# Top-k attention: scaling of the chosen probabilities moved from VectorE to ScalarE, and TensorE's order within a tile changed

## The edit

VectorE stops after the reciprocal. ScalarE applies the token mask to the inverse sums and then scales each head's 64 columns by its own inverse sum. ScalarE now copies the keys before it copies the turned probabilities, and the query after the context. TensorE issues the turn of the next tokens, the keys and the film's bias row ahead of turning the probabilities.

```diff
--- before.py
+++ after.py
@@ -1714,7 +1714,8 @@
     xt_full, xt_laid, q_full, q_laid, k_full, k_laid = (sem(n) for n in ("xT_full", "xT_laid", "q_full", "q_laid", "k_full", "k_laid"))
     s_full, s_laid, s_masked, v_full, v_laid = (sem(n) for n in ("scores", "scores_laid", "masked", "v_full", "v_laid"))
     tk = sem("top", 16 * TILES)
-    e_done, sel_done, n_step, a_done = sem("exp"), sem("selected"), sem("norm_step", 3 * TILES), sem("attn")
+    e_done, sel_done, n_step, a_done = sem("exp"), sem("selected"), sem("norm_step", 2 * TILES), sem("attn")
+    r_done = sem("recip_masked")
     a_full, a_laid, c_full, cT_laid, f_full, f_laid = (sem(n) for n in ("attnT_full", "attnT_laid", "cT_full", "cT_laid", "film_full", "film_laid"))
     xs_step, xs_done = sem("xs_step"), sem("xs_done")
 
@@ -1987,12 +1988,8 @@
         V.scalar_tensor_tensor(flat(EX[:, s, :, :]), flat(W2[:, s, :, :]), TAKEN, flat(EX[:, s, :, :]), ALU.is_equal, ALU.mult).then_inc(sel_done.sem, 1)
         e.wait_ge(sel_done.sem, sel_done.at(t + 1))
         V.tensor_reduce(sums[:, s, :], EX[:, s, :, :], AX.X, ALU.add).then_inc(n_step.sem, 1)
-        e.wait_ge(n_step.sem, n_step.at(3 * t + 1))
+        e.wait_ge(n_step.sem, n_step.at(2 * t + 1))
         V.reciprocal(rec[:, s, :], sums[:, s, :]).then_inc(n_step.sem, 1)
-        e.wait_ge(n_step.sem, n_step.at(3 * t + 2))
-        V.tensor_scalar(rec[:, s, :], rec[:, s, :], tmask[:, t:t + 1] if isinstance(t, int) else tmask[:, bass.ts(t, 1)], None, ALU.mult).then_inc(n_step.sem, 1)
-        e.wait_ge(n_step.sem, n_step.at(3 * t + 3))
-        V.tensor_tensor(EX[:, s, :, :], EX[:, s, :, :], rec[:, s, :].unsqueeze(2).to_broadcast([P, H, CTX]), ALU.mult).then_inc(a_done.sem, 1)
 
     def dve(e):
         V = nc.vector
@@ -2082,6 +2079,8 @@
             last = nc.scalar.activation(kbd[:, s, :, h, :], ps[:, 2, 0:P].rearrange("p (b j) -> p b j", b=2), ACT.Copy,
                                         scale=head_of[:, h:h + 1])
         last.then_inc(k_laid.sem, 1)
+
+    def act_query(e, t, s):
         e.wait_ge(q_full.sem, q_full.at(t + 1))
         nc.scalar.copy(qT[:, s, :], ps[:, 1, 0:P]).then_inc(q_laid.sem, 1)
 
@@ -2091,6 +2090,15 @@
         e.wait_ge(b_rstd.sem, b_rstd.at(t + 1))
         e.nop(nofuse=True)
         nc.scalar.activation(XS[:, t, :], k.xn[:, s, 0, :], ACT.Copy, scale=k.rstd[:, 1, s:s + 1]).then_inc(b_out.sem, 1)
+
+    def act_scale(e, t, s):
+
+        e.wait_ge(n_step.sem, n_step.at(2 * t + 2))
+        nc.scalar.activation(rec[:, s, :], rec[:, s, :], ACT.Copy, scale=tmask[:, t:t + 1] if isinstance(t, int) else tmask[:, bass.ts(t, 1)]).then_inc(r_done.sem, 1)
+        e.wait_ge(r_done.sem, r_done.at(t + 1))
+        for h in range(H):
+            last = nc.scalar.activation(EX[:, s, h, :], EX[:, s, h, :], ACT.Copy, scale=rec[:, s, h:h + 1])
+        last.then_inc(a_done.sem, 1)
 
     def act_scores(e, t, s):
         e.wait_ge(s_full.sem, s_full.at(t + 1))
@@ -2107,11 +2115,14 @@
         e.wait_ge(v_full.sem, v_full.at(t + 1))
         nc.scalar.copy(vs[0:CTX, s, :, :].rearrange("p b d -> p (b d)"), ps[0:CTX, 4, 0:2 * D]).then_inc(v_laid.sem, 1)
         if film:
-            e.wait_ge(a_full.sem, a_full.at(t))
-            nc.scalar.copy(aT[0:CTX, o, :], ps[0:CTX, 5, 0:P]).then_inc(a_laid.sem, 1)
+            act_scale(e, t - 1, o)
         if more(t, 2):
             e.wait_ge(xt_full.sem, xt_full.at(t + 3))
             nc.scalar.copy(k.xnT[:, s, 0:P], ps[:, 0, 0:P]).then_inc(xt_laid.sem, 1)
+            act_keys(e, t + 2, s)
+        if film:
+            e.wait_ge(a_full.sem, a_full.at(t))
+            nc.scalar.copy(aT[0:CTX, o, :], ps[0:CTX, 5, 0:P]).then_inc(a_laid.sem, 1)
         e.wait_ge(nm_done.sem, nm_done.at(t + 1))
         for h in range(H):
             last = nc.scalar.activation(EX[:, s, h, :], W[:, s, h, :], ACT.Exp, bias=nm[:, s, h:h + 1], scale=SCALE)
@@ -2120,7 +2131,7 @@
             e.wait_ge(c_full.sem, c_full.at(t))
             nc.scalar.copy(cT[:, o, :], ps[:, 6, 0:P]).then_inc(cT_laid.sem, 1)
         if more(t, 2):
-            act_keys(e, t + 2, s)
+            act_query(e, t + 2, s)
         if more(t, 3):
             act_norm_u(e, t + 3, o)
         if film:
@@ -2134,6 +2145,7 @@
         nc.scalar.copy(FO[:, t, :], ps[:, 7, 2 * D:4 * D]).then_inc(f_laid.sem, 1)
 
     def act_last_film(e, t, s):
+        act_scale(e, t, s)
         e.wait_ge(a_full.sem, a_full.at(t + 1))
         nc.scalar.copy(aT[0:CTX, s, :], ps[0:CTX, 5, 0:P]).then_inc(a_laid.sem, 1)
         e.wait_ge(c_full.sem, c_full.at(t + 1))
@@ -2151,6 +2163,7 @@
             e.wait_ge(xt_full.sem, xt_full.at(t + 1))
             nc.scalar.copy(k.xnT[:, t, 0:P], ps[:, 0, 0:P]).then_inc(xt_laid.sem, 1)
             act_keys(e, t, t)
+            act_query(e, t, t)
         act_norm_u(e, 2, 0)
         act_scores(e, 0, 0)
         pipelined_tiles(e, lambda t, s: act_step(e, t, s), tail=4)
@@ -2219,9 +2232,11 @@
             last = T.matmul(ps[:, 6, b * SEQ:(b + 1) * SEQ], vs[0:CTX, s, b, :], aT[0:CTX, s, b * SEQ:(b + 1) * SEQ], start=True, stop=True)
         last.then_inc(c_full.sem, 1)
 
-    def pe_film(e, t, s):
+    def pe_film_bias(e, t):
         e.wait_ge(f_laid.sem, f_laid.at(t))
         T.matmul(ps[:, 7, :], k.ones, bf[0:1, :], start=True, stop=False)
+
+    def pe_film(e, t, s):
         e.wait_ge(cT_laid.sem, cT_laid.at(t + 1))
         T.matmul(ps[:, 7, :], cT[:, s, :], wf, start=False, stop=True).then_inc(f_full.sem, 1)
 
@@ -2237,12 +2252,12 @@
         for b in range(2):
             last = T.matmul(ps[0:CTX, 4, b * D:(b + 1) * D], cg[:, s, b * CTX:(b + 1) * CTX], wv, start=True, stop=True)
         last.then_inc(v_full.sem, 1)
-        if film:
-            pe_attn(e, t - 1, o)
         if more(t, 2):
             pe_turn(e, t + 2, s)
             pe_keys(e, t + 2, s)
         if film:
+            pe_film_bias(e, t - 1)
+            pe_attn(e, t - 1, o)
             pe_context(e, t - 1, o)
         if more(t, 2):
             pe_query(e, t + 2, s)
@@ -2263,6 +2278,7 @@
             pe_query(e, t, t)
         pe_scores(e, 0, 0)
         pipelined_tiles(e, lambda t, s: pe_step(e, t, s), tail=4)
+        pe_film_bias(e, TILES - 1)
         pe_attn(e, TILES - 1, 1)
         pe_context(e, TILES - 1, 1)
         pe_film(e, TILES - 1, 1)
```

## The computation

```python
B, T, DT = (64, 64, 128)      # as this program calls it
H, DH, K_TOP = 4, 32, 32
scores = jnp.einsum('bthd,bghd->bhtg', Q, K) / np.sqrt(DH)
scores = jnp.where(vision_mask[:, None, None, :], scores, -jnp.inf)
topv, topi = jax.lax.top_k(scores, K_TOP)
probs = jax.nn.softmax(topv, axis=-1)
attn = jnp.zeros_like(scores).at[bi, hi, ti, topi].set(probs)
attn_mean = attn.mean(axis=1)
c_t = jnp.einsum('btg,bgd->btd', attn_mean, V) * text_mask[..., None]
scale_in, shift_in = jnp.split(c_t @ W_film_in + b_film_in, 2, axis=-1)
scale_out, shift_out = jnp.split(c_t @ W_film_out + b_film_out, 2, axis=-1)
```

## Where the time went without the edit

| | |
|---|---|
| time, median of 3 runs | 1579.25 us (1576.89 to 1580.93) |
| the profiled execution: its own time, its span | 1579.89 us, 1577.5 us |
| busy over the span: TensorE, VectorE, ScalarE, GpSimd | 89%, 71%, 56%, 44% |
| first and last scaling of the probabilities on VectorE (32 times) | begin at 514.4 and 774.3 us |
| one tile on VectorE, first maximum to first maximum, in the middle of the stage | 8.15 us (696.12 to 704.27) |
| the convolution's long run of matmuls begins | 784.80 us |

### One profiled run, no edit

One profiled execution on the slowest core, in us unless ns is written; L12 is line 12 of the kernel. 1 busy time (PEld: TensorE's weight loads), 2 busy tenths in 40 slices (PEclk: granted clock), 3 DMA queues, 4 the chain that ended last, 5 costly groups with the idle time before them and its releaser, 6 DMA issues.

```text
span 1577.5 us, 50076 instructions
## 1 busy us (share of the span) xinstructions
PE 1409.0 (89%) x17765; PEld 1083.2 (69%) x17765; DVE 1112.9 (71%) x4634; ACT 886.9 (56%) x1860; POOL 688.6 (44%) x1335
## 2 busy tenths in 40 slices
PE   6999999998776788888879779997999999999998
PEld 5888888887655444445466546666777777778886
DVE  6878777985142899999937744434889989866664
ACT  5566665665424455555303245554588888865553
POOL 4556554576433686666226411102434334333331
PEclk9999999999765687788659989998999999999999
DMA  7040000000545400000020010000000000000000
GB/s 173 2 118 0 0 0 2 6 14 25 167 141 140 90 17 12 0 0 0 2 65 0 1 35 0 0 0 2 2 3 0 0 2 3 2 9 7 7 15 21
DMA packets 66609, 42.77 MB, mean 27 GB/s; under 512 B 24589, under 2 KB 62954, under 8 KB 66346
## 3 DMA queue, kind: packets, MB, share of 16 engines
q1 hardware_dynamic: 64426, 36.78, 9.3%
q0 software_dynamic: 2048, 4.20, 0.9%
HBM read 28.38 MB, written 12.58 MB: 26 GB/s over the span
## 4 chain that ended last, share of the span: by engine, by line
PE 39%; DVE 19%; issue 7%; ACT 5%; POOL 2%; DMA 2%; DVEq 1%; SPq 0%; POOLq 0%; ACTq 0%
DVE arena L1939 5%; PE ps L769 4%; DVE arena L1933 4%; PE ps L778 4%; PE ps L2642 3%; PE ps L2649 3%; PE ps L2723 3%; PE ps L2636 2%; PE ps L2281 2%; PE ps L2692 2%; PE ps L2703 2%; PE ps L2795 2%; PE ps L2711 2%; PE ps L2764 1%; PE ps L2304 1%
## 5 line engine op out<-in xcount | busy, mean ns | idle before, releaser
L3155 POOL TENSOR_TENSOR arena<-arena 128x512 f32<-128x512 f32 x64 | 67.9, 1061 | 112.6 <-DVE arena L3079 112.6
L2401 DVE TENSOR_SCALAR_CACHE_REDUCE thr_hits<-thr_abs,thr_candidate 128x512 bf16<-128x512 f32 (+1 forms) x248 | 101.7, 475 | 0.0
L1939 DVE MATCH_REPLACE8 arena<-arena 128x64 f32<-128x64 f32 x512 | 101.5, 207 | 0.1
L2642 PE MATMUL ps<-arena,toeplitz 96*128 96x128 f32 x512 | 71.9, 284 | 9.4 <-ACT arena L2874 4.0
L1933 DVE MAX8 arena<-arena 128x8 f32<-128x64 f32 x512 | 75.8, 209 | 6.2 <-POOL arena L1819 5.5
L533 DVE TENSOR_REDUCE arena<-ps 128x16 f32<-128x1024 f32 x32 | 39.1, 1222 | 53.3 <-PE ps L354 53.3
L662 POOL TENSOR_TENSOR ln_veps<-ln_mv,eps 128x4 f32<-128x4 f32 x32 | 9.1, 286 | 154.5 <-DVE ln_mv L656 154.5
L2211 PE MATMUL ps<-ident,arena 128*64 128x128 f32 x256 | 43.7, 327 | 36.4 <-DVE arena L1995 36.3
L611 POOL TENSOR_TENSOR arena<-arena 128x1024 f32<-128x1024 f32 x32 | 61.4, 1919 | 32.7 <-DVE arena L552 32.7
L778 PEld LDWEIGHTS ps<-arena,toeplitz 128*128 128x128 f32 x512 | 63.5, 192 | 16.0 <-issue 13.3
L2642 PEld LDWEIGHTS ps<-arena,toeplitz 96*128 96x128 f32 x512 | 63.6, 195 | 15.1 <-ACT arena L2874 12.5
(11 more groups left out here) (451 smaller groups left out, 4281.2 us busy)
## 6 DMA issues: line engine op xcount, KB each, us to landing
arena<-L_ffn_packed SPq DMA_DIRECT2D x48, 128.5 KB, 2.2
toeplitz<-ssm_toeplitz_scratch SPq DMA_DIRECT2D x2, 2048.0 KB, 17.8
f_rows<-arena SPq DMA_DIRECT2D x2, 1536.0 KB, 10.1
arena<-f_rows SPq DMA_DIRECT2D x12, 256.0 KB, 3.0
f_outs<-arena SPq DMA_DIRECT2D x12, 256.0 KB, 2.2
ssm_toeplitz_scratch<-ssm_padded_kernel SPq DMA_DIRECT2D x1, 2048.0 KB, 11.8
out<-x_res SPq DMA_DIRECT2D x8, 256.0 KB, 2.3
arena<-ctx SPq DMA_DIRECT2D x2, 768.0 KB, 6.2
```

The lines of the kernel that those rows point to most:

```text
L1939: ins = V.match_replace(W2[:, s, h, :], m8[:, r, h, :], src[:, s, h, :], TAKEN)
L2401: ins = V.tensor_scalar(self.hits[:, j, at:at + n], self.abs[:, at:at + n], self.cand[:, c:c + 1].bitcast(F32), 0.0, ALU.is_ge, ALU.add, a ...
L2642: last = T_.matmul(ps[:, 0, c * P:(c + 1) * P], weights[phase].k[0:DC, c * P:(c + 1) * P], cg[0:DC, s, :], start=True, stop=True)
L3155: G_.tensor_tensor(probs, probs, rc[:, s, :].unsqueeze(2).to_broadcast([P, heads, CTX]), ALU.mult).then_inc(s_prob.sem, 1)
```

## Measured

The edit cost 1.0% of the run time.

The changed kernel takes 1595.52 us (median; 1593.02 to 1602.26) against 1579.25 us: 1.0105 times the time of before, with a 95% interval of 1.0087 to 1.0124. It is 16 us slower, where 22 us faster were forecast; the profiled execution took 1595.98 us, its span is 1593.5 us.

What follows compares the result with a forecast made beforehand. VectorE was taken to set the pace, busy 38.16 of 40 us. Saving 23 us there plus 2 us at the stage's end, less 3 us for the loop, gave 22 us: 1557 us, range 1548 to 1576.

Steps and rivals of the forecast that it cites:

- VectorE's saving: In each tile, VectorE loses the masking and the 128x256 product: 0.76 us in about 30 tiles, 23 us.
- ScalarE's added work: Per tile on ScalarE: four 128x64 products, a small one and a wait, some 1.7 us, making 6.2 against VectorE's 7.4.
- The step that failed: Bias, turn and keys fill TensorE's gap, so the higher clock (2.4 GHz) is expected for most of the stage.
- TensorE's empty 2 us: No matmul on TensorE at 694 to 696 us, waiting for the chosen probabilities; its clock then falls from 1.00 to 0.50.
- the 3 us for the loop: Loss set against the gains for tiles where the loop through ScalarE and TensorE is the longer one: 3 us.
- The other side: Clock stays low: turning and film, 4 us, loop with ScalarE's 6.2, some 9 us a tile, about 1603 us; chance 0.12 slower.
- The end of the stage: At the stage's end, the bias leaves the path and ScalarE's slower scaling is on it: about 2 us gained.

## Afterwards

### Why the prediction was wrong

**Main cause.** With the probabilities scaled on ScalarE, VectorE no longer paces the stage; TensorE and ScalarE do, in one loop, and that loop is paced by TensorE's clock. A tile takes it 6.44 us at full clock and 10.54 us at half clock, against 8.15 us before and about 7.4 us that VectorE now needs. The reason is the chain of each tile: VectorE waits for ScalarE's exponentials, these stand behind the copy of the turned probabilities, and that copy waits for TensorE. The granted clock was at half for most of the stage: 0.63 on average between 600 and 760 us, 0.81 before, with low stretches of 27 us where they had lasted 10. So 18 tiles came through in 160 us instead of 20. That the clock is the cause, and not the work that ScalarE took over, was shown by adding work: with one useless 128x128 product more in each tile, and nothing taken away, a tile at full clock was as long as without it (6.47 against 6.44 us), the clock was 0.87 on average, 22 tiles came through, and the kernel took 1561.88 us. The forecast had been 1557 us, for a clock that stays up.

**VectorE's saving was right.** The forecast took 0.76 us a tile from VectorE, 23 us in all. After the change the next tile's first maximum follows the reciprocal at once. But VectorE then waited 36.2 us, in 20 tiles, for ScalarE's exponentials, which come behind the scaling and the turned copy in ScalarE's order.

**ScalarE's added work was sized about right.** The four products take 1.06 us and the masked inverse sums 0.30 us; with waits 1.7 us had been estimated. That it stands in line with TensorE's products was said, and tiles in which that loop is the longer one were priced at 3 us in all; VectorE's waits came to 36.2 us. With the scaling moved and the order left as it was, TensorE waited 1.75 to 1.83 us in each tile and the kernel took 1671.51 us; so the price of the place is high, and the new order hides most of it.

**The step that failed was the clock.** The forecast held that the fall of the clock came from TensorE's empty 2 us, and that filling them with bias, turn and keys would keep the full clock for most of the stage; the 3 us for the loop hung on that. The gap was filled, and the clock fell all the same: at 646, 676.5 and 690.5 us, with no break longer than 0.44 us since it had last risen. One wait was taken as the only cause because it stood ahead of a fall before. The trace of before already had such a wait without a fall behind it: in the window below TensorE was busy 0.02 of 2 us (the number behind the window's length), its clock was 1.00 (the third number from the end), and it fell only at 697 us, behind the next such wait.

```profile
686.00:688.00 2.00, 0.02 (x1) 0.03 (x1) 1.74 (x7) 0.17 (x1) 1.69 (x5) 1.00 0.00 0
```

The Trainium skill, in "TensorE: Matmul & The Clock Gate", section "A second HAM failure mode: psum-queue depth-cycling", tells of a bf16 kernel in which TensorE idles briefly between groups of matmuls so often that its clock oscillates between the two levels. The trace of the changed kernel agrees in so far as its clock swings between 0.50 and 1.00, with breaks of 0.22 to 0.44 us in the tiles. That these breaks are the cause is not shown: with the product behind the film the same breaks of 0.22 and 0.44 us stood in the tiles, and the clock held for 37 us.

**The other side was described, and given too little weight.** One sentence of the forecast said that the kernel ends slower if the clock stays low: turning and film, 4 us, in one loop with ScalarE's 6.2 us, some 9 us a tile, and 1603 us. Its chance had been put at 0.12. Measured were 160 / 18 = 8.9 us a tile and 1595.52 us, but that the tile's length agrees is luck. 4 and 6.2 make 10.2, not 9, and nothing was named that overlaps; and 8.9 is the mean of tiles of 6.44 us at full clock, 10.54 us at half and mixed ones between. At half clock ScalarE's work is not what fills the loop: TensorE alone is busy 10.1 of the tile's 10.54 us.

**The end of the stage gained nothing.** 2 us had been counted, as the film's bias row would be off the path that ends last and ScalarE's scaling on it. It is the other way round. From VectorE's last selection to the convolution it was 11.9 us before (772.9 to 784.80) and is 13.3 us now (788.4 to 801.73). The bias row of before and of now, from the two chains that ended last:

```profile
778.49 2.00 PE ps L2224 x2
```

```profile
791.76 2.07 PE ps L2237 x2
```

It used to stand between context and film. Now it stands ahead of the last turning, but it waits until ScalarE has copied the film of the tile before, and begins at 791.76 us. The last scaling is done at 793.0 us, while the bias still runs (to 793.83), so the turning waits for the bias and not for the scaling. And the copy of the context (0.27 us), which the bias covered before, now stands open in the chain.

**What stays open.** Which feature of the tile decides the clock was not settled. It is not the breaks alone: with the product behind the film they are all there at a clock of 0.88, and the new order with the scaling back on VectorE has a break of 0.40 us in each tile and a clock of 0.80. It is not the matmul work alone: a copy on ScalarE that only made TensorE wait longer raised the clock from 0.63 to 0.74, and the kernel from 1595.52 to 1584.41 us. It is not the tile's length at full clock alone: 6.47 us with the product in the break gave 0.87, 6.44 us without it gave 0.63, and 6.64 us by a wait gave 0.74. Not tried was an order in which ScalarE makes the exponentials ahead of the turned copy, so that VectorE might not wait for TensorE there.

### What to carry to other kernels

When work is taken from the engine that sets the pace, price the next loop at both levels of TensorE's clock, from rows at each level, before counting the saving. A loop that is short enough only at full clock (6.44 us, but 10.54 at half, for a budget of 7.4) is a bet on the clock, and its chance belongs in the forecast. If such a kernel comes out slower with less work on it, one spare product in each tile is a cheap test whether the clock is the cause: here it turned 1.0 per cent slower into 1.2 per cent faster.

### What the runs showed of the hardware that was not expected

- One 128x128 product more in each tile, 0.38 to 0.64 us of work, raised TensorE's clock from 0.63 to 0.87 or 0.88 over 160 us and made the kernel 30 to 34 us faster, whether it filled a break or not.
- A copy on another engine that made TensorE wait 0.42 instead of 0.22 us in each full-clock tile made the kernel faster too, by 11 us, with the clock at 0.74.
- The clock fell after breaks of 0.22 to 0.44 us in the changed kernel. In the kernel before it stayed at 1.00 through a 2-us window (686 to 688 us) in which TensorE was busy 0.02 us.
